# Copying the next chunk's gather indices ahead, two columns at a time, on GpSimd of a graph kernel

### Which function is being tuned?

```python
def _mixed(x, weights, edge_weights, edge_attr, ..., src, dst):
    seg = lambda v: jax.ops.segment_sum(v, dst, num_segments=n)
    xs = x[src]
    deg_w = jnp.maximum(seg(edge_weights), 1.0)
    deg_c = jnp.maximum(seg(jnp.ones_like(edge_weights)), 1.0)
    norm = edge_weights / jnp.sqrt(deg_w[src] * deg_w[dst])
    gcn = seg(norm[:, None] * xs) @ Wgcn + bgcn
    sage = x @ Wsage_s + seg(xs) / deg_c[:, None] @ Wsage_n + bsage
    agg_w = seg(edge_weights[:, None] * xs)
    gin = ((1.0 + gin_eps) * x + agg_w) @ Wgin + bgin
    gconv = x @ Wgc1 + agg_w @ Wgc2 + bgc
    eop = seg(edge_weights[:, None] * jax.nn.relu(xs + edge_attr)) @ Wedge + bedge
    return jnp.einsum('k,knd->nd', weights, jnp.stack([gcn, sage, gin, gconv, eop]))

x = _layernorm(x + _mixed(...), axis=-1)
```

### What does the change do?

`idx` of the next chunk is filled while the gathers of this one are issued. A helper `stage(c, u, tiles)` copies the indices of chunk `c` into slot `u` and increments `staged`. It is called ahead of gathers 0, 2, 4 and 6 of a chunk, each time for two columns of the next chunk (`RUN` = 2, so `RUNS` = 4 copies a chunk). The wait for the copies stands once, at the head of the chunk that uses them, with the wait for `chunk_product` and the one increment of `gathers_begun`. The wait for the slot's last gathers moves in front of the first copy into it, one chunk earlier. The first late chunk's copies are made ahead of the pass loop. The last chunk copies a chunk that is not there: `e_src` gets one chunk more, which is filled with a copy of the first late chunk, and this is waited for once with `src_wrapped`.

```diff
+RUN = 2
+RUNS = TILES // RUN
...
-        e_src = sb("e_src", [P, CHUNKS, TILES], U32)
+        e_src = sb("e_src", [P, CHUNKS + 1, TILES], U32)
...
             pool.wait_ge(flip_used, FLIPS - DST_FLIPS)
+            nc.gpsimd.tensor_copy(e_src[:, CHUNKS], e_src[:, BASE]).then_inc(src_wrapped, 1)
+            pool.wait_ge(src_wrapped, 1)
             pool.wait_ge(base_stored, 1)
             n_pass = pool.value_load(passes[0:1, 0:1], min_val=1, max_val=WINDOWS)
+
+            def stage(c, u, tiles):
+
+                nc.gpsimd.tensor_copy(idx[:, u, tiles], e_src[:, bass.ds(c + BASE, 1), tiles].rearrange("p c j -> p (c j)")).then_inc(staged, 1)
+
+            for k in range(RUNS):
+                stage(0, 0, slice(k * RUN, (k + 1) * RUN))
...
                     for u in range(UNROLL):
                         it = v * LATE + i * UNROLL + u
-                        pool.wait_ge(gathered[u], (v * LATE_STEPS + i) * (16 * TILES))
+                        pool.wait_ge(staged, (it + 1) * RUNS)
+                        pool.wait_ge(chunk_product, it + 1)
+                        pool.sem_inc(gathers_begun, 1)
                         for j in range(TILES):
-                            if j % HALF == 0:
-                                tiles = slice(j, j + HALF)
-                                nc.gpsimd.tensor_copy(idx[:, u, tiles], e_src[:, bass.ds(i * UNROLL + u + BASE, 1), tiles].rearrange("p c j -> p (c j)")).then_inc(staged, 1)
-                                pool.wait_ge(staged, it * 2 + j // HALF + 1)
+                            if j % RUN == 0:
                                 if j == 0:
-                                    pool.wait_ge(chunk_product, it + 1)
-                                pool.sem_inc(gathers_begun, 1)
+                                    pool.wait_ge(gathered[(u + 1) % UNROLL], (v * LATE_STEPS + i + (u + 1) // UNROLL) * (16 * TILES))
+                                stage(i * UNROLL + u + 1, (u + 1) % UNROLL, slice(j, j + RUN))
                             nc.gpsimd.indirect_dma_start(
                                 out=feat[:, u, j, D:BLOCK], out_offset=None, in_=table,
```

More of the change, by code:

```diff
@@ L290, in build @@
         dst_flip_used = sem("dst_flip_used")
-        w_lifted = sem("w_lifted")
+        src_wrapped, w_lifted = sem("src_wrapped"), sem("w_lifted")
         cuts_set, sign_done, weight_done = sem("cuts_set"), sem("sign_done"), sem("weight_done")
```

### What did one profiled run look like?

The page is one execution under the profiler, slowest core; times in us unless marked ns, Lnnn a source line. Parts: engine busy times, 40 slices in busy tenths (PEclk is TensorE's granted clock), DMA queues, the critical chain, the costliest instruction groups (busy, mean ns, idle before and its releaser), DMA issues.

```text
span 2089.6 us, 23385 instructions
## 1 busy us (share of the span) xinstructions
PE 1518.1 (73%) x6037; PEld 1013.6 (49%) x6037; DVE 932.7 (45%) x2539; ACT 816.8 (39%) x1119; POOL 1417.9 (68%) x1746
## 2 busy tenths in 40 slices
PE   2017676687887868778878778788788778787856
PEld 1017666554544545444545444445454445454536
DVE  7982666433434343434333344344343343343426
ACT  5973233343443433333333434334343434344313
POOL 7767776666666666666666666666666666666661
PEclk9999777799988989999989999899898999998977
DMA  5123443322222222222222222222222222222241
GB/s 103 27 59 83 109 114 104 75 55 49 60 45 59 60 44 50 62 52 50 58 48 60 54 50 51 64 51 50 54 60 49 45 61 54 50 60 44 60 95 37
DMA packets 83186, 126.12 MB, mean 60 GB/s; under 512 B 29494, under 2 KB 31269, under 8 KB 82821
## 3 DMA queue, kind: packets, MB, share of 16 engines
q0 software_dynamic: 45056, 48.85, 14.0%
q1 hardware_dynamic: 36371, 74.90, 11.3%
q10 hardware_dynamic: 1650, 1.04, 0.2%
HBM read 121.29 MB, written 3.40 MB: 60 GB/s over the span
## 4 chain that ended last, share of the span: by engine, by line
POOL 56%; issue 39%; POOLq 2%; PE 1%; DMA 0%; DVE 0%; DVEq 0%
POOL ring L565 47%; POOL early_x L526 6%; POOL idx L560 3%; POOLq L560 1%; PE psum L1340 1%; PE psum L1341 1%; POOLq L561 0%; DMA early_idx<-in_src 0%; POOLq L564 0%; POOLq L563 0%; PE psum L1260 0%; POOLq L553 0%; DMA ring<-node_table,idx 0%; POOLq L89 0%; DVE ring L1158 0%
## 5 line engine op out<-in xcount | busy, mean ns | idle before, releaser
L565 POOL DMA_INDIRECT ring<-node_table,idx x1280 | 1228.1, 959 | 577.7 <-issue 312.4
L1279 PE MATMUL psum<-table_sb,early_x 128*128 128x455 f32 x2240 | 924.9, 566 | 0.0
L1260 PE MATMUL psum<-ring 128*128 128x120 f32 x2560 | 434.5, 340 | 391.7 <-DVE ring L1075 380.0
L1279 PEld LDWEIGHTS psum<-table_sb,early_x 128*128 128x128 f32 x2240 | 437.0, 201 | 404.6 <-issue 404.6
L1260 PEld LDWEIGHTS psum<-ring 128*128 128x128 f32 x2560 | 403.0, 247 | 467.6 <-DVE ring L1075 379.1
L654 ACT ACTIVATE ring<-attr 128x512 f32<-128x512 f32 x160 | 100.7, 629 | 982.8 <-DVE attr L952 982.8
L949 DVE TENSOR_TENSOR psum<-e_w,ring 128x8 f32<-128x8 f32 x160 | 28.9, 181 | 997.8 <-DMA ring<-node_table,idx 997.8
L687 ACT ACTIVATE early_x<-early,minus_ids 128x256 f32<-128x256 f16 x560 | 368.6, 741 | 9.6 <-DMA early<-key_rows 9.1
L526 POOL DMA_INDIRECT early_x<-in_x,early_idx x128 | 122.4, 956 | 49.0 <-issue 44.9
L690 ACT ACTIVATE early_x<-early_x,ones 128x1792 f32<-128x1792 f32 x80 | 143.1, 1788 | 2.6
L1075 DVE TENSOR_TENSOR ring<-ring,psum 128x320 f32<-128x320 f32 x320 | 141.6, 484 | 5.0
(11 more groups left out here) (156 smaller groups left out, 655.6 us busy)
## 6 DMA issues: line engine op xcount, KB each, us to landing
attr<-in_edge_attr SPq DMA_DIRECT2D x79, 512.0 KB, 3.6
ring<-node_table,idx POOLq DMA_INDIRECT x1280, 2.5
early<-in_edge_attr SPq DMA_DIRECT2D x36, 256.0 KB, 2.8
src_all<-in_src SPq DMA_DIRECT2D x16, 512.0 KB, 4.5
early<-key_rows SPq DMA_DIRECT2D x10, 512.0 KB, 3.8
early_x<-degree_rows SPq DMA_DIRECT2D x2, 1568.0 KB, 16.1
early_x<-in_x,early_idx POOLq DMA_INDIRECT x128
node_table<-table_sb SPq DMA_DIRECT2D x1, 1666.0 KB, 6.3
```

Source lines behind the costliest of these rows:

```text
L565: nc.gpsimd.indirect_dma_start(out=feat[:, u, j, D:BLOCK], out_offset=None, in_=table, in_offset=bass.IndirectOffsetOnAxis(ap=idx[:, u, j: ...
L1260: last = nc.tensor.matmul(to[:, 0:3 * WINDOW], features[:, j, 0:2 * D], hots[:, j].rearrange("p k n -> p (k n)"), start=(j == 0), stop=(j ...
L1279: last = nc.tensor.matmul(pick_ps[k % 2].rearrange("p (b c) -> p b c", b=SPLIT), node_hot[:, k, a], table_sb[:, a * SPLIT:(a + 1) * SPLIT, ...
```

### What were the times without the change?

| | |
|---|---|
| profiled execution, its own time | 2091.41 us |
| its span | 2089.6 us |
| median of 3 runs | 2091.52 us |
| GpSimd busy | 1417.9 us, 68% |
| TensorE busy | 1518.1 us, 73% |
| VectorE busy | 932.7 us, 45% |
| ScalarE busy | 816.8 us, 39% |
| granted TensorE clock, mean of the span | 0.89 |

### What happened to the run time?

New time over old: 0.9017, so faster.

The changed kernel takes 1884.65 us (median of 8 runs, 1883.44 to 1888.37) against 2090.86 for the kernel before: ratio 0.9017, 95% interval 0.9007 to 0.9027. That is 206 us less, where 185 were forecast (1906). Five later runs gave a median of 1886.10. The profiled execution takes 1885.18 us, with a span of 1883.4.

A forecast was written before the change was run, and what follows sets the result against it. GpSimd's row of gathers was taken as the bound: 160 x (9.99 + 0.32) + 20 + 12 = 1681.6 us, 187 less than 1868.8; with 2 ahead of the loop and the end unchanged, 2091.4 becomes 1906 us, range 1835 to 1985.

The forecast's parts named there:

- The wait on the copies goes: GpSimd's late chunks: without the restart after each of two copies, 1.49 us of each 11.48 us chunk goes, leaving 9.99.
- Four copies at 0.08 us each: Between running gathers on GpSimd: each copy nobody waits for adds 0.08 us, 0.32 us for a chunk; bounds 0 and 0.20.
- The new waits are met: GpSimd's waits for slot gathers and TensorE's product, up to 2.5 us earlier than now, are met; no time added.
- The 13 longer gaps stay: GpSimd gaps of 1.83 us instead of 0.30, one in each 12 chunks: all 20 us left in the forecast.
- the first of the prediction's two readings: The 13 long gaps are a sequencer late with the next gather; gathers queued ahead cover them, 20 us more go.
- Nothing added for VectorE's addition: Line 952 locking out GpSimd copies: the rule gave an estimate of 15 us in all; the sum took 0.
- Ahead of the loop: One copy, its wait and four copies behind the first 24 gathers: up to 2.4 us on the path, 2 taken.
- The end unchanged: The 43 us behind the last gather, a chain of TensorE, VectorE and ScalarE, stay as they are.
- One drain a chunk stays: Rival: waits at the chunk's head keep one 0.8 us gap in place of 0.3; adds 80, 1986 us; chance 0.10.
- TensorE becomes the bound: Rival: chunks with two picked tiles make TensorE limit the loop at 10.8 us a chunk; +74, 1980 us; chance 0.08.
- The restart belongs to the copy: Rival: the gather after any copy pays 0.75 us, so 12.99 us a chunk; +242, 2333 us, slower; chance 0.07.
- Nothing changed: Rival: a new wait of the same length fills the gaps, so the time stays the same; chance 0.03.

The follow-up runs named there:

- the eighth copy: Eight copies of one column a chunk, one ahead of each gather, in place of the changed kernel's four of two columns: 1961.14 us, ratio 0.9375.

### Why was the prediction right, and where it was off?

**The wait on the copies goes (0.75 us each, 1.49 a chunk).** Right. The chunk fell from 11.48 to 10.27 us where 10.31 was forecast. It is the restart of an empty queue: the kernel before with one wait a chunk in place of two took 1994 us, and the changed kernel with its own four copies and a wait behind each took 2307. Each of these four waits measures 0.65 us against the same copies without it.

**Four copies at 0.08 us each.** Right in size: 0.07. The row of the memset, with a gap of 0.16 us behind an operation that nobody waits for, was the right neighbour; the gap behind a copy is 0.15. This is 6 us of the 21 that the forecast was too high.

**The new waits are met.** Right: four times a gather waited for a TensorE product, 0.6 us in all, no longer each than the ordinary gap behind a copy.

**The 13 longer gaps stay ("So I leave all 20 us").** This step failed, and it is the largest part of the miss: all 13 went, 20 us. The reason taken from the earlier trace rows, that the early gap of 6.64 us came although gathers were queued ahead, doesn't carry over. What the runs show is an order by what is queued behind the chunk's last wait: nothing queued gives 1.83 us (before, one wait, a wait each); one gather queued, since the eighth copy stands ahead of gather 7, gives 1.24; two gathers or more give no longer gap. The sequencer's own instructions show the rest. In the changed kernel its register work for the second and third copy of a chunk (line 552) is normally 1.1 us apart, as at 930.5; at 826.9 it is 3.4 us apart:

```profile
L552 POOLq FUSED_REGOPS  x2: 46/56/66, 930.5 to 931.6; - x2
```

```profile
L552 POOLq FUSED_REGOPS  x2: 46/53/60, 826.9 to 830.3; - x2
```

This comes 13 times, 96 gathers apart, each time 2.34 us over the normal step. In the kernel before, 13 steps of the sequencer, at the same gathers, take 4.24 us in place of 1.89, which is 2.35 us over. So the sequencer is late as before, gathers queued ahead cover it, and the first of the prediction's two readings of these gaps was the right one. The early gap is still there with 5.88 us, so it is something else or a longer case of it. What makes either was not tried.

**Nothing added for VectorE's addition ("so I add nothing").** This step failed too, in the other direction. Gathers and copies beyond the pattern cost 22 us in the loop (160 x (10.41 - 10.27)), where 12 were carried over from before. The copies of the trace before had a median of 192 ns because they did not stand where the addition runs, not because the addition does no harm: 10 gathers over 1.25 us stood in that trace after 370 us already. Nor is line 952 the only one of its kind, as the prediction has it: the addition of the picked chunks (0.42 us, line 1008, 40 times) holds GpSimd too, as the longest copy in the version with the cut shows. With the addition cut into four, the time falls by 10 us. The Trainium skill (SBUF — State Buffer, SBUF: two separate sides) says that a VectorE instruction with two SBUF inputs keeps out a GpSimd instruction that reads SBUF until it ends; by that rule the traces agree for the copy, which ended 0.04 us after the addition. The estimate of 15 us worked out from it was nearer than the 0 that the sum took.

**Ahead of the loop (2 us).** The step over the five copies and the wait, from the last of the first 24 gathers to the next, is 3.09 us and not 1.25, so 1.8 us where up to 2.4 were bounded:

```profile
39.12 0.95 POOL L528 DMA_INDIRECT early_x<-in_x,early_idx  x1 [0.30 <-issue]
40.07 0.19 POOL L545 COPY e_src<-e_src 128x8 uint32<-128x8 uint32 x1
41.14 0.55 POOL L552 COPY idx<-e_src 128x2 uint32<-128x2 uint32 x4 [0.88 <-POOL e_src L545]
42.21 0.96 POOL L528 DMA_INDIRECT early_x<-in_x,early_idx  x1 [0.52 <-issue]
```

But the first late gather starts at 178.53 us, only 0.6 us later than before. The long gap ahead took up 0.8 us, and that first gather needs no restart any more.

**The end unchanged.** It is 3.4 us shorter, 39.4 us behind the last gather and not 42.8. The two windows, before and after, differ most in the granted clock (the third number from the end, 0.81 and 0.93):

```profile
2046.80:2089.60 42.80, 28.77 (x212) 28.17 (x212) 29.14 (x54) 18.45 (x22) 0.00 (x1) 0.81 0.13 39
```

```profile
1844.00:1883.40 39.40, 27.50 (x233) 26.81 (x232) 30.12 (x58) 18.33 (x22) 0.00 (x0) 0.93 0.14 43
```

That the clock makes the difference was not tried. When the changed kernel was profiled again, the same stretch took 41.3 us at a clock of 0.88, so about 2 of the 3.4 us are no more than the difference between two executions of one kernel.

The terms of this one profile add up: 6 (chunk), 20 (gaps), -10 (addition and other long ones), 1.5 (start) and 3.4 (end) are 21 us, from 1906 to 1885. The two failed steps have opposite signs, so that the forecast came as near as 21 us is in part luck.

**The rivals.** One drain a chunk stays: no. Its price of 0.5 us was a little low, as a wait measures 0.65. That the kernel with one wait a chunk took 1994 us, near the rival's 1986, is chance, as that kernel makes two copies and not four. TensorE becomes the bound: no, not down to 8.2 us a chunk; the 8.5 us that the prediction worked out (its terms give 60.1 us for seven chunks, not 59.8) was too high. The restart belongs to the copy: no, the gap behind a copy is 0.15 us. Nothing changed: no.

### What carries over to other kernels?

An engine that waits for its own last instruction pays for the restart of an empty queue, here 0.65 us beside a copy of 0.19. Prepare an operand early enough that at least two of the long instructions are still queued when the wait is met. Then take as few small instructions as the buffers allow, since their price goes by their count (one copy in place of four was worth another 34 us). And when a change moves instructions of GpSimd in time, look at what VectorE runs at the new place: a quiet row at the old place says nothing of it.

### What did the runs show of the hardware?

- A gather of 128 rows holds GpSimd for 1.25 us from start to start when it is not held up. A short copy ahead of it, of 1 to 8 columns, costs 0.07 to 0.09 us, as it mostly fills the 0.30 us gap that stands there anyway.
- A gather, not only a copy, is held by VectorE's addition with both operands in SBUF, up to 1.47 us in place of 0.94, when it starts between 0.03 us into it and some 0.17 us before its end. It ends 0.81 to 0.84 us after the addition, a copy 0.04 us after it. A gather that already runs is not held, and does not hold the addition (125 cases).
- In the loop, the sequencer of GpSimd is late by 2.34 to 2.35 us once in 96 gathers, in the changed kernel as in the one before. It is once in 12 chunks with two, four and eight copies a chunk, and once in 16 chunks with six gathers a chunk (sequencer steps of 5.15 us in place of 2.80), which is 96 gathers again. So it goes with the gathers and not with the chunks, the turns of the loop or the number of copies.
- TensorE's granted clock in the main stretch was 0.90 where TensorE was busy 79% of it (before), 0.95 at 85% (changed) and 1.00, the full 2.4 GHz throughout, at 100% (six gathers). The changed kernel was busy on TensorE for 1440.8 us with the same matmuls, in place of 1518.1.
